# First tile of x held in the FFN's activation buffer, with its layernorm on three engines

## What was changed

x of tile 0 is loaded once, in four transfers of 1 MB, into `hid`, the buffer of the FFN's hidden activations, which is unused until the first unit's relu. The constants go through ACT's DMA queue; the f32 forms of `wx` and `wdt` land in `hid` too, and POOL casts them instead of ACT. `ld` is no longer used by constants or by x of tile 0, so its first three weight halves are issued right behind x. In the new `first_ln` the squares' sums are on ACT and the plain sums on DVE, the scaling is on ACT, the transposes go to two banks in turn (`ps_m` and `ps_z`), and DVE does the evictions. The 160 columns of the projection are collected over all four token groups in the two banks of `ps_f` and copied once. The broadcast load of B and C for tile 0 is split into six pieces, the rows of the first two states first. `P0` goes from -12 to 0: no unit stands ahead of the first scan, and the spacing of the 896 later units becomes 1.914 positions instead of 1.927. Tiles 1 to 7 keep their layernorm as it was.

```diff
-P0 = -12
+P0 = 0
 GAP0 = 2.7
 GAP = (NPOS + 12 - P0 - UPT * GAP0) / (NU - UPT)
...
-        tk["wx0"] = dma(ld[:, 0:2048], wx_d[:, 0:2048], s_cst)
-        dma(ld[:, 2048:2560], wx_d[:, 2048:2560], s_cst)
...
+        hidf = hid[:, :].bitcast(F32)
+        wx_f, wdt_f = hidf[:, 0:2560], hidf[:, 2560:4608]
+
+        def x0(ts):
+            return hidf[:, 8192 + ts * 2048:8192 + (ts + 1) * 2048]
+
+        for ts in range(4):
+            tk["x0", ts] = dma(x0(ts), x_d[ts * 128:(ts + 1) * 128, :], s_x0[ts])
+
+        def const(to, of):
+            return done(ACT.dma_start(to, of), s_cst, 16)
...
-        need(ACT, tk["cst"])
-        tk["wx"] = done(ACT.copy(wx_sb[:, :], ld[:, 0:2560]), s_act)
-        need(SP, tk["wx"])
-        tk["wdt_ld"] = dma(ld[:, 0:2048], wdt_d[:, :], s_cst)
...
+        def make_constants():
+            need(POOL, tk["cst"])
+            tk["wx"] = done(POOL.tensor_copy(wx_sb[:, :], wx_f), s_pool)
+            tk["wdt"] = done(POOL.tensor_copy(wdt_sb[:, :], wdt_f), s_pool)
...
-                    need(SP, tk["ld_free", i - NLD] if i >= NLD else tk["wdt"])
+                    need(SP, past("ld_free", i - NLD))
...
+        ps_trs = (ps_tr, ps_z[:, 0:256].bitcast(BF16))
+
+        def first_ln():
+            for ts in range(4):
+                for hf in range(2):
+                    c = ts * 2 + hf
+                    buf = x0(ts)[:, hf * 1024:(hf + 1) * 1024]
+                    need(ACT, tk["x0", ts], tk.get("junk"))
+                    tk["junk"] = done(ACT.activation(xnt[:, 0:1024], buf, AF.Square,
+                                                     accum_out=ln[:, c:c + 1]), s_act)
+                    need(DVE, tk["x0", ts])
+                    tk["sum0"] = done(DVE.reduce_sum(ln[:, 8 + c:9 + c], buf, axis=AX.X), s_dve)
+            need(ACT, tk["cst"], tk["junk"])
+            for fn in chain:
+                fn()
+            for i in range(16):
+                ts, g = divmod(i, 4)
+                need(ACT, tk["ln_nmr"], past("xT", i - 2))
+                tk["xnt", 0, i] = done(ACT.activation(
+                    xnt[:, (i % 2) * 512:(i % 2 + 1) * 512], x0(ts)[:, g * 512:(g + 1) * 512],
+                    AF.Identity, scale=ln[:, 44 + ts:45 + ts], bias=ln[:, 48 + ts:49 + ts]),
+                    s_act)
+                if i == 1:
+                    make_constants()
+                need(PE, tk["xnt", 0, i], tk["cst"], past("ev0", i - 2))
+                for b in range(4):
+                    o = (i % 2) * 512 + b * 128
+                    ins = PE.transpose(ps_trs[i % 2][:, b * 128:(b + 1) * 128],
+                                       xnt[:, o:o + 128], idb[:, :])
+                tk["xT", i] = done(ins, s_pe)
+                need(DVE, tk["xT", i])
+                to = xn[:, ts * 2048 + g * 512:ts * 2048 + (g + 1) * 512]
+                tk["ev0", i] = tk["xT_ev", 0, ts] = done(
+                    DVE.tensor_copy(to, ps_trs[i % 2][:, 0:512]), s_dve)
+                if g == 3:
+                    need(SP, tk["ev0", i])
+                    tk["xs", 0] = dma(scr_x[0, ts], xn[:, ts * 2048:(ts + 1) * 2048], s_xs)
+                    need(PE, tk["ev0", i], tk["wx"])
+                    for lo, hi, o in ((128, 160, 512), (0, 128, 0)):
+                        for c in range(NDC):
+                            ins = PE.matmul(
+                                ps_f[0:hi - lo, o + ts * 128:o + (ts + 1) * 128],
+                                wx_sb[:, c * 160 + lo:c * 160 + hi],
+                                xn[:, ts * 2048 + c * 128:ts * 2048 + (c + 1) * 128],
+                                start=(c == 0), stop=(c == NDC - 1))
+                        if lo:
+                            tk["bc_mm"] = done(ins, s_pe)
...
+            bc0 = f_t[0:32, 0:256].bitcast(BF16)
+            need(DVE, tk["bc_mm"])
+            tk["ps_free", -1] = done(DVE.tensor_copy(bc0, ps_f[0:32, 512:1024]), s_dve)
+            need(SP, tk["ps_free", -1])
+            tk["bs", 0] = tk["bs0"] = dma(scr_bc[0].rearrange("(r t) -> r t", r=32), bc0, s_bs)
+            need(ACT, tk["dr_mm"])
+            tk["ps_free", -2] = tk["dr", 0] = done(ACT.copy(dr[:, 0:TT], ps_f[:, 0:512]), s_act)
+
+        at(-200, first_ln)
...
-            need(ACT, tk["mm", m])
+            need(ACT, tk["mm", m], tk["wx"], tk["wdt"], tk["xnt", 0, 15], tk["sum0"])
...
-        for k in range(NT):
+        for k in range(1, NT):
             plan_ln(k, 256 * (k - 1))
...
-        for i in range(4):
-            at(-15, lambda i=i: load_bct(0, i))
+        for i, (lo, hi) in enumerate(((0, 2), (16, 18), (2, 8), (18, 24), (8, 16), (24, 32))):
+            at(-15, lambda i=i, lo=lo, hi=hi: load_bct(0, lo, hi, i))
```

More of the change, by code:

```diff
@@ L124, in build_nc @@
         s_cst = sem("s_cst")
+        s_x0 = [sem(f"s_x0{i}") for i in range(4)]
         s_pe, s_act, s_dve, s_pool = sem("s_pe"), sem("s_act"), sem("s_dve"), sem("s_pool")
@@ L130, in build_nc @@
         s_xc = [sem("s_xc0"), sem("s_xc1")]
-        s_bct = [sem(f"s_bct{i}") for i in range(4)]
+        s_bct = [sem(f"s_bct{i}") for i in range(6)]
         s_xz = [sem("s_xz0"), sem("s_xz1")]
@@ L175, in build_nc @@
-        dma(idf[:, :], idf_d[:, :], s_cst)
-        tk["cst"] = dma(idb[:, :], idb_d[:, :], s_cst)
+        hidf = hid[:, :].bitcast(F32)
[6 more added lines that the diff above has]
+            return done(ACT.dma_start(to, of), s_cst, 16)
+        const(idb[:, :], idb_d[:, :])
@@ L178, in build_nc @@
+        const(cv_sb[:, :], cv_d[:, :])
+        const(wx_f, wx_d[:, :])
+        const(wdt_f, wdt_d[:, :])
+        const(negA[:, :], alog_d[:, :])
+        const(bdt_sb[:, :], bdt_d[:, :])
+        const(dpar_sb[:, :], dpar_d[:, :])
+        const(usc_sb[:, :], usc_d[:, :])
+        const(dsos[:, :], dsc_d[:, :])
+        const(osc_sb[:, :], osc_d[:, :])
+        tk["cst"] = const(idf[:, :], idf_d[:, :])
         ACT.add_instruction(mybir.InstLoadActFuncSet(
             name=nc.get_next_instruction_name(), act_func_set_id=6, ins=[], outs=[]))
-        need(ACT, tk["cst"])
@@ L190, in build_nc @@
-        need(ACT, tk["wdt"])
+        def make_constants():
+            need(POOL, tk["cst"])
+            tk["wx"] = done(POOL.tensor_copy(wx_sb[:, :], wx_f), s_pool)
+            tk["wdt"] = done(POOL.tensor_copy(wdt_sb[:, :], wdt_f), s_pool)
+            t = done(ACT.activation(negA[:, :], negA[:, :], AF.Exp), s_act)
+            need(ACT, t)
+            done(ACT.mul(negA[:, :], negA[:, :], cv_sb[:, 2:3]), s_act)
+            t = done(ACT.mul(dsos[:, :], dsos[:, :], osc_sb[:, 0:1]), s_act)
+            need(ACT, t)
@@ L223, in set_jobs, with chain0, chain1 @@
                 at(pos, run)
+        def chain0():
+            need(POOL, tk["junk"], tk.get("sum0"))
+            a = ln[:, 0:16].rearrange("p (c h) -> p c h", h=2)
+            tk["ln_sum"] = done(POOL.tensor_tensor(ln[:, 16:24], a[:, :, 0], a[:, :, 1],
+                                                   ALU.add), s_pool)
+        def chain1():
+            need(ACT, tk["ln_sum"])
+            done(ACT.mul(ln[:, 24:28], ln[:, 20:24], -1.0 / D), s_act)
+            t = done(ACT.mul(ln[:, 28:32], ln[:, 16:20], 1.0 / D), s_act)
+            need(ACT, t)
+            tk["ln_m2"] = done(ACT.activation(ln[:, 32:36], ln[:, 24:28], AF.Square), s_act)
@@ new lines, in chain2, with chain3 @@
+        def chain2():
+            need(POOL, tk["ln_m2"])
+            tk["ln_var"] = done(POOL.tensor_tensor(ln[:, 36:40], ln[:, 28:32], ln[:, 32:36],
+                                                   ALU.subtract), s_pool)
+        def chain3():
+            need(ACT, tk["ln_var"])
+            t = done(ACT.activation(ln[:, 40:44], ln[:, 36:40], AF.Ln,
+                                    bias=cv_sb[:, 0:1]), s_act)
+            need(ACT, t)
+            tk["ln_rstd"] = done(ACT.activation(ln[:, 44:48], ln[:, 40:44], AF.Exp,
+                                                scale=cv_sb[:, 1:2]), s_act)
@@ new lines, in chain4 @@
+        def chain4():
+            need(POOL, tk["ln_rstd"])
+            tk["ln_nmr"] = done(POOL.tensor_tensor(ln[:, 48:52], ln[:, 24:28], ln[:, 44:48],
+                                                   ALU.mult), s_pool)
+        chain = (chain0, chain1, chain2, chain3, chain4)
+        ps_trs = (ps_tr, ps_z[:, 0:256].bitcast(BF16))
[44 more added lines that the diff above has]
+                            tk["bc_mm"] = done(ins, s_pe)
+            tk["ln_free", 0] = tk["xnt", 0, 15]
+            tk["m_free"] = tk["ev0", 14]
+            tk["z_free"] = tk["ev0", 15]
+            tk["dr_mm"] = done(ins, s_pe)
+            bc0 = f_t[0:32, 0:256].bitcast(BF16)
[5 more added lines that the diff above has]
+            tk["ps_free", -2] = tk["dr", 0] = done(ACT.copy(dr[:, 0:TT], ps_f[:, 0:512]), s_act)
@@ L243, in plan_ln @@
                     stat(ts, hf))
[L245 to L276, removed]
+            for i, fn in enumerate(chain):
                 at(base + 78 + 2 * i, fn)
```

(43 more changed lines are left out.)

## The program it belongs to

```python
def attn(x, W_xproj, W_dt, b_dt, A_log, D_param):     # N = 16 states, R = 128
    xz = einsum('btd,rd->btr', x, W_xproj)
    delta_r, B_mat, C_mat = xz[..., :R], xz[..., R:R+N], xz[..., R+N:]
    delta = softplus(einsum('btr,dr->btd', delta_r, W_dt) + b_dt)
    A = -exp(A_log)
    dA = exp(delta[..., None] * A)
    Bu = delta[..., None] * B_mat[:, :, None, :] * x[..., None]
    h[t] = dA[t] * h[t-1] + Bu[t]                      # a scan over 2048 tokens
    y[t] = sum(h[t] * C_mat[t][:, None, :], axis=-1)
    return y + x * D_param

def ffn(x, up_weight, down_weight, up_scale, down_scale, output_scale):
    hidden = relu(einsum('bsd,hd->bsh', x, sign(up_weight)) * up_scale)      # 8192 wide
    return einsum('bsh,dh->bsd', hidden, sign(down_weight)) * down_scale * output_scale

xn = layernorm(x)                                      # over 2048 features
out = x + attn(xn, ...) + ffn(xn, ...)                 # x: [16, 2048, 2048] f32
```

## Where the time went without the edit

| | before |
|---|---|
| time, median of 3 runs | 4593.83 us (4590.36 to 4747.52) |
| profiled execution, its own time | 4597.26 us |
| its span | 4596.2 us (cores 4568.7 to 4596.2) |
| PE busy | 4152.3 us, 90% |
| DVE busy | 4159.7 us, 91% |
| POOL busy | 3899.7 us, 85% |
| ACT busy | 2635.6 us, 57% |
| HBM read, written | 570.98 MB, 117.70 MB |

### Profiler output for the unedited kernel

How to read it: one execution, slowest core, us unless ns; L and a number is a source line. 1 busy time by engine, 2 the same in 40 slices (tenths; PEclk the granted TensorE clock), 3 DMA queues, 4 the chain that set the end, 5 groups by cost and what they waited for, 6 DMA issues and landing times.

```text
span 4596.2 us, 72422 instructions; the slowest of 8 cores (4568.7 to 4596.2 us)
## 1 busy us (share of the span) xinstructions
PE 4152.3 (90%) x21120; PEld 2061.6 (45%) x21120; DVE 4159.7 (91%) x3456; ACT 2635.6 (57%) x4718; POOL 3899.7 (85%) x2716
## 2 busy tenths in 40 slices
PE   2777777789999999999999999999999999999999
PEld 1333333344544445444544455444554445544444
DVE  0788888889999999999999999999999999999997
ACT  4788766756545664455545665465544665445432
POOL 0678877789898898998989999989899998998986
PEclk8889888899999999999999999999999999999999
DMA  5888889843455334543454434543355434543343
GB/s 173 242 247 251 250 261 277 257 133 111 135 159 146 101 110 145 157 131 101 122 177 133 113 107 141 169 130 106 110 160 155 118 104 121 161 123 84 92 114 109
DMA packets 557576, 693.45 MB, mean 151 GB/s; under 512 B 102400, under 2 KB 364800, under 8 KB 552832
## 3 DMA queue, kind: packets, MB, share of 16 engines
q1 hardware_dynamic: 557184, 688.82, 51.9%
HBM read 570.98 MB, written 117.70 MB: 150 GB/s over the span
## 4 chain that ended last, share of the span: by engine, by line
DVE 29%; PE 20%; issue 19%; POOL 12%; DMA 9%; ACT 8%; DVEq 1%; SPq 1%; ACTq 0%; POOLq 0%
DVE ps_h L444 24%; PE ps_f L584 17%; DMA ld<-w 7%; POOL acc L485 6%; POOL Bu L429 5%; DVE w_t L473 3%; ACT ps_h L421 2%; PE ps_z L510 2%; ACT wr L541 1%; DVE acc L473 1%; DMA ld<-x 1%; POOL u L406 1%; ACT xnt L292 1%; PE ps_m L336 1%; ACT hid L594 1%
## 5 line engine op out<-in xcount | busy, mean ns | idle before, releaser
L429 POOL TENSOR_TENSOR Bu<-u,bct 128x512 f32<-128x512 f32 x2048 | 2573.4, 1275 | 520.7 <-DVE ps_h L444 490.2
L584 PE MATMUL ps_f<-xn,wr 128*128 128x512 bf16 x8192 | 1861.6, 386 | 186.2 <-ACT wr L541 65.5
L584 PE MATMUL ps_f<-hid,wr 128*128 128x512 bf16 x8192 | 1863.3, 387 | 129.5 <-ACT st L455 81.2
L444 DVE TENSOR_TENSOR_SCAN ps_h<-ps_h,st,Bu 128x512 f32<-128x512 f32 x1536 | 1900.5, 1275 | 26.1 <-ACT ps_h L421 26.0
L421 ACT ACTIVATE ps_h<-delta,negA 128x512 f32<-128x512 f32 x2048 | 1331.4, 682 | 601.1 <-DVE w_t L473 312.5
L584 PEld LDWEIGHTS ps_f<-xn,wr 128*128 128x128 fp8e4 x8192 | 795.3, 99 | 1203.9 <-issue 329.4
L584 PEld LDWEIGHTS ps_f<-hid,wr 128*128 128x128 fp8e4 x8192 | 808.3, 99 | 1103.9 <-issue 219.1
L485 POOL TENSOR_TENSOR acc<-acc,w_t 128x1024 f32<-128x1024 f32 x512 | 1205.1, 2354 | 26.5 <-DVE w_t L473 26.4
L473 DVE TENSOR_TENSOR w_t<-ps_h,bct 128x1024 f32<-128x1024 f32 x768 | 940.2, 1224 | 118.4 <-POOL acc L485 49.2
L444 DVE TENSOR_TENSOR_SCAN ps_h<-ps_h,Bu 128x512 f32<-128x512 f32 x512 | 602.7, 1215 | 179.1 <-ACT ps_h L421 178.9
L455 ACT COPY st<-ps_h 128x2 f32<-128x2 f32 x768 | 119.8, 156 | 1013.6 <-DVE w_t L473 558.9
(11 more groups left out here) (41 smaller groups left out, 1158.1 us busy)
## 6 DMA issues: line engine op xcount, KB each, us to landing
wr<-scr_w SPq DMA_DIRECT2D x896, 256.0 KB, 2.8
ld<-w SPq DMA_DIRECT2D x256, 512.0 KB, 6.1
ld<-x SPq DMA_DIRECT2D x128, 512.0 KB, 4.5
bct<-scr_bc SPq DMA_DIRECT2D x32, 1024.0 KB, 7.0
scr_w<-wr SPq DMA_DIRECT2D x128, 256.0 KB, 6.7
xz<-x SPq DMA_DIRECT2D x128, 256.0 KB, 3.8
scr_z<-xz SPq DMA_DIRECT2D x128, 256.0 KB, 4.8
zf<-scr_z SPq DMA_DIRECT2D x128, 256.0 KB, 3.9
```

The source lines that it names most:

```text
L429: tk["Bu", g] = done(POOL.tensor_tensor(Bu[:, b * TT:(b + 1) * TT], u_t[:, :], bct[:, n * TT:(n + 1) * TT], ALU.mult), s_pool)
L444: tk["scan", g] = done(DVE.tensor_tensor_scan(h, h, Bu[:, b * TT:(b + 1) * TT], first, ALU.mult, ALU.add), s_dve)
L584: ins = PE.matmul(ps_f[:, b * 512:(b + 1) * 512], W[:, i * 128:(i + 1) * 128], rhs, start=(i == 0 and (up or q == 0)), stop=(i == 15 and ( ...
```

## Measured

Faster: a run takes 0.89% less time than it did.

The kernel is 0.9% faster: the ratio to the kernel before is 0.9911, with a 95% interval of 0.9889 to 0.9934. The forecast was 4548 us.

A forecast was written before the change was run, and what follows sets the result against it. The weight stream was taken to bound the kernel up to 934.5 us, then DVE and PE, both nearly full. An earlier last weight gave 32 us, 12 fewer positions up to 26 more; about half made 46 us: 4548 us, range 4528 to 4574.

The forecast's parts named there:

- an earlier stream of weights: Weight stream after the opening: starts in earnest once the broadcast has passed, last sign at about 902 us, 32 us earlier.
- half of 26 us for the 12 positions: Behind the last weight: 12 fewer positions save 26 us if DVE's positions set the pace, nothing if PE's units do.
- The opening was forecast 59 us shorter: Opening before the first scan: first scan near 69 us instead of 127.7 us, 59 us earlier.
- the first term: Start of the opening: 6.6 MB of x and constants take about 27 us at 242 GB/s, statistics end near 31 us.
- The weight stream sets the pace: Stretch up to the last signed weight, at 934.5 us before the change: the weight stream sets the pace.
- the remaining signs, put at 820 us: Weight signs after the next weight near 82 us: they take 820 us as before, so the last is at about 902 us.
- Both are near full, so I take about half: Behind the last weight: DVE 2882 and PE 2899 of 3000 us busy, so 46 us gain, between 32 and 58.
- The strongest way to the other side: Whole kernel: weight stream on shared HBM gains nothing, denser units delay DVE by 0.7% of 3600 us; about 4605 us.

## Looking back

### Why the prediction was right, and which of its terms were not

**The main cause.** The time of this kernel is the moment at which the last f32 weight is signed plus what stands behind it, and the change shortened both. On the slowest core the last sign moved from 934.5 to 915.1 us (19.4 us, from the shorter opening), and the rest from 3661.7 to 3638.5 us (23.2 us, from `P0`, the place of the first unit, which moves the last weight behind 11 scans more): together the 42.6 us by which the span fell. The two were separated by profiles of two more kernels, in means over the cores. With the new opening but `P0` at -12 the last sign came at 902.3 us and 3659.6 us followed; the changed kernel has 903.3 and 3637.8 us, the kernel before 923.1 and 3659.7 us. With `P0` = 0 alone in the kernel before, 3639.2 us followed a last sign at 930.5 us, and the kernel was 0.5% faster (ratio 0.9952, 0.9923 to 0.9981). By the mean spans `P0` gave 13.0 us in the old opening and 20.8 us in the new one, the opening 20.9 us with `P0` at -12 and 28.7 us with `P0` at 0. The measured times alone wouldn't divide the gain: the intervals of the ratios overlap (0.9935, 0.9891 to 0.9979, with `P0` back, against 0.9911, 0.9889 to 0.9934). How the gain divides in the last sign is known to some 10 us, not better, since each split comes from one profiled execution; the rest agrees within some 6 us over the cores of each of the four.

**The forecast of 4548 us was right (about 4551 measured), and the closeness is in part luck, because two misses cancelled.** It took 32 us for an earlier stream of weights, which was 13 us too much, and half of 26 us for the 12 positions, which was 10 us too little.

**The opening was forecast 59 us shorter and was 53.7 us shorter.** The first scan was put at 69 us and came at 74.0 us. The terms were the statistics done near 31 us, 27 us of transposes and projections, and 8 us from there to the scan; they add up to 66 us, not 69. Measured on the slowest core, the first transpose starts at 36.2 us, the transposes and projections take 28 us, and the scan starts 9 us after them. So the first term was the one that was most off. The chain of statistics waited for the last constant until 32.9 us, though the last statistic was ready near 28.5 us. The chain that ended last in the changed kernel (start us, us, what) starts so, and below it stands what the DMA engines had moved up to 33 us:

```profile
7.75 25.00 DMA idf<-identf
35.10 1.52 ACT xnt L290 x2
...
DMA packets 2592, 8.42 MB, mean 255 GB/s; under 512 B 1184, under 2 KB 1440, under 8 KB 1824
```

The forecast had counted 6.6 MB of x and constants at 242 GB/s. By 33 us 8.42 MB were moved, at 255 GB/s: the three weight halves that are now issued right behind x are 1.6 MB of it, and the forecast left them out. It also didn't ask which transfer ends the wait. That the halves cost those microseconds is argued from the volume and wasn't tried.

The Trainium skill, in DMA: Bandwidth & Descriptors, section "Issuing engines are not separate DMA queues", says that transfers started by different engines end up on the same 16 DMA engines and interleave. The trace agrees: the small last constant, issued on ACT's queue at 7.75 us beside x on SP's queue, landed 25.0 us later. Part of that wait is its own queue's, where `wx` and `wdt`, 2.3 MB, stood ahead of it.

**"The weight stream sets the pace" was right.** With only half of each weight transferred (all but the first three halves) the kernel took 4469.98 and 4473.61 us, the last sign came at 825.1 instead of 903.3 us in the mean, DMA share and rate from 130 to 800 us fell from 0.89 and 253 GB/s to 0.69 and 194 GB/s, and 3637.4 us still followed. In the changed kernel ACT waited 164.8 us in all for weights before its signs.

**The earlier stream was put at 32 us and measured 19.4 us on the slowest core.** The forecast let the whole shift of the first weight behind the broadcast arrive at the last one. That weight was put at 82 us and came at 87.8 us: 3 us of this are the later broadcast (66.0 instead of 63), the rest is a longer wait behind it, 21.8 instead of 19.5 us. Then the remaining signs, put at 820 us as before, took 827.3 us; why is open. In the profiles of the changed kernel and of the four variants with whole transfers the signs last 833 to 839 us from first to last in the mean of the cores, and 830.6 us in the kernel before, wherever they start, so a first sign that comes earlier brings the last one forward, less a few us. The part shown directly: with the 16 evictions of tile 0's transposes back on ACT, and all of them in one PSUM bank, the first sign came 18.0 us later and the last 21.0 us, and the kernel was 19 us slower by its ratio (0.9952, 0.9910 to 0.9995). The whole opening gives 27.2 us at the last sign with `P0` = 0 (930.5 - 903.3), and 20.8 us with `P0` at -12 (923.1 - 902.3). The undone form can't be set against these as a share, since it is more serial than the old one, which scaled two blocks before each pair of transposes.

**"Both are near full, so I take about half" was the step that failed.** DVE was busy for 2882 and PE for 2899 of 3000 us, both were read as possible limits, and the 26 us of 12 positions were halved. PE wasn't a limit there: the positions, that is DVE with its partners, set the pace behind the last weight. Over the cores 334.0 scans have run at the last sign before the change, 344.6 after it and 368.3 in a kernel that differs from the changed one only by `P0` = 24, and the rest is 2.135, 2.136 and 2.138 us for each scan that is left. The density of the units behind the first 128 rose by 0.7% and 2.1%, and with it the units' weight loads from 1500 to 4000 us, from 9820 over 9880 to 10006, while the scans there were 1182, 1181 and 1179. Had PE set the pace, the loads couldn't have risen and the rest wouldn't have fallen. Its busy time, on cores with all records, rose from 2899 to 2902 us over 2909 to 2911 us to 2935 to 2939 us of 3000. So the positions count in full: 10.6 scans fewer at 2.14 us are 22.7 us, and 21.8 us were measured in the mean and 23.2 us on the slowest core. Against the full 26 us the difference is mostly that the last sign passed 10 to 12 scans more, not 12 on every core; the denser units cost next to nothing (0.003 us of 2.135 per scan with `P0` = 24, 5 us over 1680 scans). Which of DVE's partners shares in the 2.14 us wasn't tried.

The Trainium skill, in Perfetto Trace Analysis, section "Identifying the Most-Contended Engine", says that the busy share of matmuls is no good measure of how near TensorE is to its limit, because pipelined instructions look smaller in the trace. The trace agrees that the share is no such measure: a PE that was 96.6% busy took on 1.9% more weight loads. The reason that the page gives isn't shown by it.

**A term that the forecast left out: `P0` can also delay the stream.** In the old opening, `P0` = 0 alone moved the last sign by 7.4 us to later, in the new one by 1.0 us. In both openings the first three weight halves already lie in their slots and the fourth has to wait for the 4 MB broadcast anyway: the fourth sign moved by 0.7 us to later in the old opening (113.0 to 113.7 us) and by 1.0 us to earlier in the new one (87.6 to 86.6 us). So the start of the stream doesn't explain the 7.4 us, and its cause is open. With `P0` = 24 that cover is used up: fourth sign at 126.8 us, first sign 52.5 us later, last sign 49.1 us later, rest 46.1 us shorter, and the kernel took 4553.37 and 4557.64 us, no better than the change.

**The strongest way to the other side, a weight stream that gains nothing and a DVE slowed by denser units (4605 us), did not come about:** the last sign moved by 19.4 us, and the scans of the late stretch fell from 1182.9 to 1181.4 in the mean of the cores. The 4605 us don't follow from their terms either: 0.7% of 3600 us on top of 4594 us are 4619 us.

**What stays open.** Why eight cores with equal work sign their last weight up to 25 us apart wasn't tried, nor whether the stream is limited by the core's own DMA engines or by memory that cores share, nor why the stream from the fourth to the last sign took 810 us in the kernel before and 815 to 817 us in the changed kernel and in those with one of its two parts.

### What to carry to other kernels

Cut a kernel at the point where its limit changes and price each side by its own rate: an opening goes into the time of that point, and a shift in the order of two woven sequences changes how much stands behind it. Whether a second nearly full engine is a limit is read from the count of both engines' steps per stretch in two kernels with different load, not from its busy share. An offset such as `P0` is free at most while something else (here the broadcast behind filled slots) covers the later start, so try it in both directions.

### What the runs showed of the hardware that was not expected

- In one execution the cores differ by their stream of weights and by hardly anything else: in the changed kernel the last sign lies between 889.5 and 915.1 us, the span between 4527.6 and 4553.6 us, and the rest between 3635.6 and 3640.8 us. The metric is set by whichever core is last in the stream.
- PE could take 1.9% more weight loads in 2500 us (9820 to 10006), and be busy for 2935 to 2939 instead of 2899 to 2902 of 3000 us, with only 3 scans fewer in 1182. Behind the last weight each scan costs 2.135 to 2.138 us in seven kernels whose units differ in density by up to 2.1%.
- A constant of 64 KB, the last of eleven on its queue, took 25.0 us to land, with 2.3 MB ahead of it there and 4 MB of x and three halves of weights on their way on another; up to 33 us the core moved 8.42 MB, at 255 GB/s.
